# Attention block on one core: rows and maxima moved by other queues, sums inverted in another shape, the beginning in another order

**Trace summary.** How to read it: one execution, slowest core, us unless ns; L and a number is a source line. 1 busy time by engine, 2 the same in 40 slices (tenths; PEclk the granted TensorE clock), 3 DMA queues, 4 the chain that set the end, 5 groups by cost and what they waited for, 6 DMA issues and landing times.

```text
span 1175.1 us, 16047 instructions
## 1 busy us (share of the span) xinstructions
PE 969.1 (82%) x5168; PEld 412.6 (35%) x5168; DVE 842.2 (72%) x1452; ACT 653.1 (56%) x1266; POOL 222.1 (19%) x303
## 2 busy tenths in 40 slices
PE   6182788989989889998999879998967878898992
PEld 4041332334444244443444334444323223232321
DVE  4085786796677777778767776677858876988943
ACT  1000566564666657766576655765745555756790
POOL 2110332102221232214122032221311000010011
PEclk9685799897989999999899898999989887888996
DMA  8443037410111341014211143100342211111021
GB/s 271 115 122 124 3 79 231 93 25 11 44 53 52 76 97 24 16 25 112 67 37 28 48 108 78 25 8 19 78 107 52 68 45 35 25 42 25 12 37 27
DMA packets 43723, 74.77 MB, mean 64 GB/s; under 512 B 13205, under 2 KB 20759, under 8 KB 42007
## 3 DMA queue, kind: packets, MB, share of 16 engines
q1 hardware_dynamic: 37014, 70.97, 24.2%
q10 hardware_dynamic: 6628, 2.77, 0.9%
HBM read 37.51 MB, written 28.47 MB: 56 GB/s over the span
## 4 chain that ended last, share of the span: by engine, by line
PE 49%; DMA 13%; DVE 13%; issue 9%; ACT 7%; SPq 4%; POOL 3%; ACTq 1%; POOLq 0%; DVEq 0%
PE acc L739 14%; DMA max_rows<-mT 9%; PE single L723 9%; PE single L709 9%; DVE mx L1043 6%; ACT prob L853 5%; PE single L777 4%; PE single L764 4%; PE single L683 3%; DVE osum L1065 2%; SPq L570 2%; DMA q_rows<-parts 2%; PE single L751 2%; PE single L695 2%; PE single L673 1%
## 5 line engine op out<-in xcount | busy, mean ns | idle before, releaser
L1043 DVE TENSOR_REDUCE mx<-single 128x1 f32<-128x512 f32 x1024 | 645.2, 684 | 246.0 <-PE single L709 240.8
L853 ACT ACTIVATE prob<-single 128x512 f32<-128x512 f32 x1024 | 539.6, 607 | 382.7 <-PE single L723 335.0
L709 PE MATMUL single<-ks,qs 49*128 49x512 f32 x1024 | 240.3, 464 | 107.0 <-ACT prob L853 65.7
L723 PE MATMUL single<-qs,ks 51*128 51x512 f32 x1024 | 259.9, 507 | 58.5 <-DVE mx L1043 41.9
L739 PE MATMUL acc<-prob,va 128*17 128x512 f32 x2048 | 293.2, 646 | 2.8 <-ACT oraw L860 1.5
L723 PEld LDWEIGHTS single<-qs,ks 51*128 51x128 f32 x1024 | 102.6, 196 | 369.4 <-issue 131.9
L709 PEld LDWEIGHTS single<-ks,qs 49*128 49x128 f32 x1024 | 106.2, 201 | 179.8 <-ACT prob L853 106.2
L1065 DVE RECIPROCAL osum<-osum 128x512 f32<-128x512 f32 x16 | 53.5, 3345 | 28.5 <-DMA osum<-oraw 28.5
L683 PE MATMUL single<-hT,wqkv 128*128 128x512 f32 x128 | 66.3, 652 | 2.5 <-ACT hT L814 2.4
L777 PE MATMUL single<-wfc,ge 128*128 128x256 f32 x256 | 64.8, 397 | 0.4
L739 PEld LDWEIGHTS acc<-prob,va 128*17 128x17 f32 x2048 | 34.5, 97 | 87.1 <-issue 53.1
(11 more groups left out here) (76 smaller groups left out, 509.5 us busy)
## 6 DMA issues: line engine op xcount, KB each, us to landing
ks<-k_rows SPq DMA_DIRECT2D x32, 408.0 KB
qs<-q_rows SPq DMA_DIRECT2D x64, 196.0 KB
q_rows<-parts SPq DMA_DIRECT2D x96, 128.0 KB, 2.8
k_rows<-parts SPq DMA_DIRECT2D x96, 128.0 KB, 2.4
oT<-oraw SPq DMA_DIRECT2D x128, 32.0 KB, 2.3
osum<-oraw SPq DMA_DIRECT2D x128, 32.0 KB, 2.5
xs<-in_x SPq DMA_DIRECT2D x4, 512.0 KB, 11.0
out<-xn SPq DMA_DIRECT2D x16, 128.0 KB, 1.8
```

Source lines behind the costliest of these rows:

```text
L709: mm = pe.matmul(to[t], qs[g][rows, h, qt * P:(qt + 1) * P], ks[g][rows, h, kh * 512:(kh + 1) * 512], start=True, stop=True)
L723: mm = pe.matmul(to[t], ks[g][rows, h, s * P:(s + 1) * P], qs[g][rows, h, :], start=True, stop=True)
L853: act.activation(prob[:, step % DEEP, h * TILES + t, :], banks(e)[t], ACT.Exp).then_inc(exp_done, 1)
L1043: dve.tensor_reduce(mx[:, item(u, i) % 2, t, h * TQ + qt, kh:kh + 1], banks(e)[t], AX.X, ALU.max).then_inc(mx_out, 1)
```

**Starting point.**

| what | before |
|---|---|
| time, median of 3 (lowest to highest) | 1168.41 us (1167.92 to 1176.93) |
| profiled execution: its own time, its span | 1177.03 us, 1175.1 us |
| granted TensorE clock, mean | 0.903 |
| PE busy | 969.1 us (82%) |
| DVE busy | 842.2 us (72%) |
| ACT busy | 653.1 us (56%) |
| POOL busy | 222.1 us (19%) |
| first `sm` scores, first `st` scores | 61.0 us, 116.0 us after the start |

**Task.**

```python
# layer 0
mod = silu(c) @ ada_w.T + ada_b              # six shifts, scales and gates
h = modulate(layernorm(x), shift_msa, scale_msa)
attn = where(mask, q @ k.T * HD ** -0.5, -1e9)   # mask = pad[q] & pad[k]
x = x + gate_msa * ((softmax(attn) @ v) @ proj_w.T + proj_b)
h = modulate(layernorm(x), shift_mlp, scale_mlp)
x = x + gate_mlp * (gelu(h @ fc1_w.T + fc1_b) @ fc2_w.T + fc2_b)
# layer 1: h = gamma * LN(x) + beta, gamma and beta linear in c
out = (softmax(q @ k.T) / D ** 0.5) @ v @ Wp.T + bp
h1 = out + x
result = gamma * LN(h1) + beta + h1
```

**Patch.** Rows: the mask's row and the rows of ones leave the transfers of q and k, which are now of 48 rows. Ones are set by GpSimd in SBUF once; the mask's row is loaded into each slot separately, and not at all for units without a mask. Maxima: `mput` is issued by SyncE instead of ScalarE and stands two steps behind `mstore` instead of one; LEAD is 15 instead of 13. Sums: a DMA lays each item's sums out as 128x16, VectorE inverts these (`orec`), a DMA stores them to DRAM and another spreads them (`oput`); the multiplication comes an item later, and the projections may start at step 12 instead of 6. Beginning: 14 and 30 products with the identity are added on TensorE, ScalarE issues half of the first three stores, the larger modulation weights and the second half of x are loaded after the first keys and queries, and several jobs of the first unit move among the first steps.

```diff
-LATE = DEEP + 3
-LEAD = 13
+LATE = 12
+LEAD = 15
+WARM = (14, 30)
+QR = QW // CW
...
-        return [("mstore", *e[1:]) for e in max_rows(step)] + [("mput", *e[1:]) for e in max_rows(step - 1)]
+        return [("mstore", *e[1:]) for e in max_rows(step)] + [("mput", *e[1:]) for e in max_rows(step - 2)]
...
+    add("qk", 0, 4)
     add("qk", 0, 0)
-    add("qk", 0, 4)
     for cc in range(CC):
         add("lnT", 0, 0, 1, cc)
-    plan.append(("mask",))
+    plan += [("second", 4), ("second", 0)]
     add("qk", 0, 5)
-    plan += [("kload", 0, 0), ("qload", 0, 0), ("kload", 0, 1), ("qload", 0, 1)]
-    add("mod", 1)
-    add("qk", 0, 2)
-    add("qk", 0, 6)
-    add("qk", 0, 7)
-    plan += [("kload", 0, 2), ("qload", 0, 2), ("kload", 0, 3), ("qload", 0, 3)]
-    side = [e for n in range(2) for b in range(B) for _, es in job("rows", n, b) for e in es]
+    plan.append(("second", 5))
+    plan += [("warm", 1), ("kload", 0, 0), ("qload", 0, 0), ("kload", 0, 1), ("qload", 0, 1), ("mask",)]
+    side = [e for j in (6, 7, 2) for _, es in job("qk", 0, j) for e in es]
+    side += [("kload", 0, 2), ("qload", 0, 2), ("kload", 0, 3), ("qload", 0, 3)]
+    side += [e for tp in range(4) for _, es in job("v", 0, tp) for e in es]
+    side += [e for _, es in job("mod", 1) for e in es]
+    side += [e for n in range(2) for b in range(B) for _, es in job("rows", n, b) for e in es]
     side += [e for j in (1, 3) for _, es in job("qk", 0, j) for e in es]
-    side += [e for tp in range(4) for _, es in job("v", 0, tp) for e in es]
...
-        if now > 2 * KT and s == DEEP + 1 and now // KT % 2 == 0:
-            pu, pi = divmod(now // KT - 1, ITEMS)
+        if now > KT and s == KT - 2:
+            plan.append(("orec", *divmod(now // KT - 1, ITEMS)))
+        if now > KT and s == KT - 1:
+            plan.append(("oput", *divmod(now // KT - 1, ITEMS)))
+        if now > 2 * KT and s == 3 and now // KT % 2 == 1:
+            pu, pi = divmod(now // KT - 2, ITEMS)
             plan.append(("onorm", pu, *divmod(pi // 2, CC)))
...
-            def set_rows():
-                sp.wait_ge(mask_done, 1)
+            def store_mask():
+                sp.wait_ge(mask_done, 2)
                 sp.dma_start(mask_rows, mk).then_inc(mask_stored, 16)
-                sp.wait_ge(mask_stored, 16)
-                for b in range(B):
-                    sp.dma_start(k_rows[b, :, ROW_MASK, :, :], mask_rows[b:b + 1, 1:2, :].to_broadcast([GROUPS, HG, N])).then_inc(mask_set, 16)
...
             def load_keys(u, g):
...
-                    sp.dma_start(kd[g][t * HALF:t * HALF + ROWS, :, :].rearrange("p h n -> p (h n)"),
+                    sp.dma_start(kd[g][t * HALF:t * HALF + ROW_MASK, :, :].rearrange("p h n -> p (h n)"),
                                  k_rows[u % 2, g, :, t * PAIRS:(t + 1) * PAIRS, :].rearrange("r h n -> r (h n)")).then_inc(k_loaded[g], 16)
+                if u <= B:
+                    sp.wait_ge(mask_stored, 16)
+                    sp.dma_start(kd[g][ROW_MASK:P:HALF, :, :], mask_rows[u:u + 1, 1:2, :].to_broadcast([TILES, PAIRS, N])).then_inc(k_loaded[g], 16)
...
+            def put_maxima(u, i):
+                n = item(u, i)
+                k = n % 2
+                sp.wait_ge(mrow_stored[k], 16 * (n // 2 + 1))
+                for t in range(TILES):
+                    row_ = t * HALF + ROW_MAX
...
+                    sp.dma_start(dst, src).then_inc(mrow_in[k], 16)
...
                 for h in range(HG):
+                    sums = bass.AP(oraw, (h * CW + HD) * wide + n % 2 * QW, [[wide, 1], [QR, CW], [1, QR]])
+                    sp.dma_start(rec[h * CW:(h + 1) * CW, n % 2, :], sums).then_inc(sums_in[n % 2], 16)
+                for h in range(HG):
                     d = slice(at + h * HD, at + (h + 1) * HD)
...
+            def spread_sums(u, i):
...
+                sp.wait_ge(rec_done, n + 1)
+                sp.dma_start(sum_rows[k].rearrange("h (p q) -> (h p) q", p=CW), rec[:, k, :]).then_inc(rec_stored[k], 16)
+                sp.wait_ge(rec_stored[k], 16 * (n // 2 + 1))
+                src = sum_rows[k].rearrange("h (o q) -> h o q", o=1).to_broadcast([HG, HD, QW])
+                sp.dma_start(osum[at:at + HALF, n // 2 % 2, :], src).then_inc(sums_out[n % 4], 16)
...
+            def warm(e):
...
+                for _ in range(WARM[e[1]]):
+                    mm = pe.matmul(acc[:, 0:P], idf[:, :], idf[:, :], start=True, stop=True)
...
-            def mput(e):
-                n = item(e[1], e[2])
-                k = n % 2
-                act.wait_ge(mrow_stored[k], 16 * (n // 2 + 1))
...
+            def second(j):
...
+                for block_, part in enumerate((Q_ROWS, K_ROWS)[j // 4]):
...
+                    act.dma_start(dst.rearrange("d h n -> (d h) n"), parts[HALF:P, k, part, :].bitcast(F32)).then_inc(stored[k], 16)
...
-            def onorm(e):
-                n = counts[e] - 1
-                for k in range(2):
-                    dve.wait_ge(o_copied[k], 16 * 2 * HG * (n + 1))
-                dve.reciprocal(osum[:, n % 2, :], osum[:, n % 2, :]).then_inc(osum_done, 1)
+            def orec(e):
+                n = item(e[1], e[2])
+                k = n % 2
+                dve.wait_ge(sums_in[k], 16 * HG * (n // 2 + 1))
+                dve.reciprocal(rec[:, k, :], rec[:, k, :]).then_inc(rec_done, 1)
...
+            def ones(g):
+                pool.memset(ks[g][:, :, :].bitcast(F32), 1.0).then_inc(ones_set[g], 1)
```

More of the change, by code:

```diff
@@ L51 @@
 ROWS = ROW_MAX + PARTS
+SHARED = ((0, 4), (0, 0), (0, 5))
 STORES = 16 * len(Q_ROWS) * 2
@@ L170, in put_max @@
     def put_max(step):
-        return [("mstore", *e[1:]) for e in max_rows(step)] + [("mput", *e[1:]) for e in max_rows(step - 1)]
-    plan += [("stats", 0, 0, 0), ("silu",), ("stats", 0, 0, 1), ("xn", 0, 0, 0)]
+        return [("mstore", *e[1:]) for e in max_rows(step)] + [("mput", *e[1:]) for e in max_rows(step - 2)]
+    plan += [("warm", 0), ("stats", 0, 0, 0), ("silu",), ("stats", 0, 0, 1), ("xn", 0, 0, 0)]
     add("mod", 0)
@@ L178, in schedule @@
         add("lnT", 0, 0, 0, cc)
-    plan += [("quarter",), ("xn", 0, 0, 1)]
+    plan.append(("xn", 0, 0, 1))
+    add("qk", 0, 4)
     add("qk", 0, 0)
-    add("qk", 0, 4)
     for cc in range(CC):
         add("lnT", 0, 0, 1, cc)
-    plan.append(("mask",))
+    plan += [("second", 4), ("second", 0)]
     add("qk", 0, 5)
-    plan += [("kload", 0, 0), ("qload", 0, 0), ("kload", 0, 1), ("qload", 0, 1)]
-    add("mod", 1)
-    add("qk", 0, 2)
-    add("qk", 0, 6)
-    add("qk", 0, 7)
-    plan += [("kload", 0, 2), ("qload", 0, 2), ("kload", 0, 3), ("qload", 0, 3)]
-    side = [e for n in range(2) for b in range(B) for _, es in job("rows", n, b) for e in es]
+    plan.append(("second", 5))
[5 more added lines that the diff above has]
+    side += [e for n in range(2) for b in range(B) for _, es in job("rows", n, b) for e in es]
     side += [e for j in (1, 3) for _, es in job("qk", 0, j) for e in es]
-    side += [e for tp in range(4) for _, es in job("v", 0, tp) for e in es]
     room = -(-len(side) // LEAD)
@@ L263, in schedule @@
     plan += [("pv", last, ITEMS - 1, s) for s in range(KT + 1 - DEEP, KT)] + [("evac", last, ITEMS - 1)]
-    plan += [("ocopy", last, ITEMS - 1), ("onorm", last, QH - 1, CC - 1)]
+    plan += [("ocopy", last, ITEMS - 1), ("orec", last, ITEMS - 1), ("oput", last, ITEMS - 1), ("onorm", last, QH - 1, CC - 1)]
     plan += [e for x in front(last, 1) if x is not GAP for e in x[1]]
@@ L340, in build @@
         counts[e] = seen[e[0]]
[L342 to L343 removed]
+    q_rows = nc.dram_tensor("q_rows", (2, QH, GROUPS, ROW_MASK, HG, QW), F32, kind="Internal").ap()
+    k_rows = nc.dram_tensor("k_rows", (2, GROUPS, ROW_MASK, HG, N), F32, kind="Internal").ap()
     max_rows = nc.dram_tensor("max_rows", (2, PARTS * HG * TQ, P), F32, kind="Internal").ap()
+    sum_rows = nc.dram_tensor("sum_rows", (2, HG, QW), F32, kind="Internal").ap()
     mask_rows = nc.dram_tensor("mask_rows", (3, 2, N), F32, kind="Internal").ap()
@@ L373, in build @@
         mpart = sb("mpart", [P, 2, TILES, PARTS, PAIRS * TQ], F32R)
-        mT = sb("mT", [P, 2, PARTS * HG * TQ])
+        mT = sb("mT", [P, PARTS * HG * TQ])
         oraw = sb("oraw", [P, 2, QW])
         osum = sb("osum", [P, 2, QW])
+        rec = sb("rec", [P, 2, QR])
         oT = sb("oT", [P, CC, N])
@@ L424, in build @@
         mask_done = sem("mask_done")
+        mask_stored = sem("mask_stored")
+        ones_set = [sem(f"ones_set{i}") for i in range(SLOTS)]
+        quarter_done = sem("quarter_done")
+        warmed = sem("warmed")
         acc_cleared = sem("acc_cleared")
-        mask_stored = sem("mask_stored")
-        mask_set = sem("mask_set")
         modulation_done = sem("modulation_done")
@@ L449, in build @@
         mT_done = sem("mT_done")
-        o_copied = [sem(f"o_copied{i}") for i in range(2)]
-        osum_done = sem("osum_done")
+        o_copied = [sem(f"o_copied{i}") for i in range(4)]
```

(129 more changed lines are left out.)

27 lines of the change are left out of this document (9 added, 18 removed).

**Estimate beforehand.** The prediction took TensorE to bound the middle and DMA to be the path in the beginning. It credited 50 us and 22 us: 1168 - 50 - 22 = 1096 us, range 1062 to 1135.

**Effect.** Run time went down by 8.0%.

The changed kernel takes 1079.71 us (median of 4 runs, 1076.38 to 1081.57) against 1172.67 us (now the median of 4): a ratio of 0.9205 (95% interval 0.9149 to 0.9260), 93 us less.

What follows compares the result with a forecast made beforehand.

Steps and rivals of the forecast that it cites:

- ScalarE waits 47.4 us ... these issues move to SyncE: Middle: ScalarE's wait for the stored maxima goes as SyncE issues their way back; shares the 50 us credit with the reciprocals.
- The prediction's own danger: SyncE, issuing in order, holds the maxima's way back: 32 items, each 2.7 us late, cost 86 us, about 1182 us; slower 0.04.
- two more steps of lead hide part of the store: Beginning: two more steps hide part of the first maxima's 14.4 us store and 5.3 us return, costing two steps of maxima.
- Each a hole in the stream of maxima: Middle: VectorE's sixteen reciprocals of 3.3 us, 53.5 us in all, and 28.5 us waiting for input should nearly vanish on 128x16.
- The term of the middle: Over 256 steps, 50 us credited of TensorE's 108 us of idle time, since TensorE bounds the stretch.
- The beginning: Path is DMA; first maxima's scores start some 18 us earlier, two more steps of lead; 22 us credited in all.
- The end: Last stretch: four issues in a row traded for two more DMA hops; left as it is, no gain credited.

**Why the prediction was right, and where its reasons were not.**

The forecast was 1096 us (1062 to 1135); 1079.7 us was measured. The direction and the range hold. Of the reasons one holds, two were wrong, and the largest cause was not among them: that the time came out near the forecast is in part luck.

- **The main cause of the measured gain is the number of rows in the loads of q and k.** With each load of 51 or 49 rows cut into 48 and the rest, and nothing else changed, the kernel before took 1107.3 us, by the ratio 61 us less (0.9475, 0.9382 to 0.9567). In its profiled execution 23 us of that lie ahead of the first scores for the exponentials and 43 us in the middle. In the trace of before such a load ended in 6 us with a DMA share of 0.19, as much as three engines of sixteen, and the 16 KB store of the maxima issued beside it landed after 14.5 us. At the same place with the loads cut, the share was about 1 and the store had landed within 2.5 us. The prediction named the smaller transfers nowhere; it read the slow store as a given.
- **Wrong step: "ScalarE waits 47.4 us ... these issues move to SyncE".** The wait was seen rightly and its reason wrongly. The issues alone, moved to SyncE in the kernel before, gave 1182.7 us and no gain (ratio 1.017, 0.993 to 1.041): ScalarE's wait was gone, and TensorE waited 38 us in the middle for the same rows, which it had not done before. In the changed kernel with the issue put back on ScalarE the time was 1064.2 us, 15 us below the changed kernel by the medians and 6 us by the ratios. The changed kernel with the wide reciprocals took 1123.0 us with the issue on SyncE and 1112.2 us with it on ScalarE. All three pairs point the same way, though no single pair is clear of its interval. The prediction's own danger, SyncE taking its issues in order, is what the rows then show: TensorE waits 17.1 us for rows that SyncE puts back late. The move has cost something like 6 to 15 us where 86 us was feared.
- **Wrong step: two more steps of lead hide part of the store.** Lead 15 and two steps put into the kernel before left its first scores for the exponentials where they were (115.6 us, 116.0 before) and made the whole slower: 1200.6 us, ratio 1.025 (1.010 to 1.039). Lead 13 and one step put into the changed kernel (with ScalarE issuing) changed 1064.2 to 1071.1 us, within the intervals.
- **Right, and sized too small: the reciprocals.** "Each a hole in the stream of maxima" holds. With the sums' part undone, that is with the sixteen reciprocals of 3.34 us put back, the changed kernel took 1123.0 us, 43 us more by the medians and 53 by the ratios; with the issue on ScalarE the same edit took 1064.2 to 1112.2 us, 48 us more. VectorE had been relieved of 46 us. The prediction gave 50 us for this and ScalarE's wait together, as a share of TensorE's idle time.
- **The term of the middle was sized by the wrong measure.** It was 50 us and measured 78.5 us. Idle time did fall by 40 us, near what was credited. But a stall costs more than its idle time: TensorE's busy time fell by another 38 us for nearly the same matmuls (4940 and 4930), as the mean granted clock of the middle went from 0.92 to 0.96. At one load of 51 rows the trace of before shows it: after 6 us without work TensorE ran at 0.50 (1.2 GHz) for 4 us and at 0.52 for 4 more, and was back at 1.00 (2.4 GHz) after that. The sum had no term for that. The same is seen in reverse with the wide reciprocals: of the 43 us that the middle lost, 17 were idle time (81.6 to 98.5 us) and 26 busy time, at a clock of 0.93.
- **The beginning: 22 us forecast, 17.5 us measured, in part for another reason.** The first scores for the maxima did come 18 us earlier (61.0 to 43.0 us), as forecast. But cutting the loads alone brought the first scores for the exponentials from 116.0 to 93.4 us, earlier than the changed kernel's 98.5. What the changed kernel loses there is mostly SyncE's order: with the way back on ScalarE these scores came at 92.7 us, and with lead 13 besides at 90.5 us. The chain of the changed kernel's beginning has six stores of q (92.57 to 96.27 us) right before the rows are put back (start us, us, what).

```profile
95.67 0.60 SPq L572
...
96.32 0.45 SPq L618
...
96.81 1.70 DMA qs<-max_rows
...
98.55 0.80 PE single L758 x2
```

- **The end** was left as it was, and so it stayed: from the last scores to the end 31.5 us in both.

The parts were measured in different surroundings and don't add: 61 us (rows) and 43 to 53 us (sums), less 6 to 15 us (SyncE), stand beside 93 us. What the later projections, the matmuls with the identity, the rows of ones kept in SBUF, the other order of the beginning and the second queue for the first stores are worth by themselves was not tried.

**What to carry to other kernels.**

When a small DMA is slow, look at the DMA share in the stretch ahead of it. Here a share that stood at 0.19, 3/16, with every engine of the core idle was a large transfer on few engines, and cutting it to 48 rows was worth 61 us, where moving the wait to another queue or asking earlier gained nothing. A wait that the profile puts on an engine is no proof that the engine is the trouble; find out whether the awaited thing comes sooner once the engine is free of it. And where TensorE bounds a stretch, look at the granted clock behind each stall before a removed stall is priced: here 40 us less of idle time came with 38 us less of busy time in the middle.

**What the runs showed of the hardware that was not expected.**

- A store of 16 KB issued by ScalarE at the same time as SyncE's loads of 51 and 49 rows landed after as much as 14.5 us (5.8 to 14.5 us in the ten places of the middle where the chain runs through it, 14.2 to 16.1 us in nine with lead 15). Beside loads of 48 rows the chain runs through it twice, for 5.6 and 6.7 us, or not at all. A queue of its own did not keep it apart; the Trainium skill, page "DMA: Bandwidth & Descriptors", section "Issuing engines are not separate DMA queues", says that DMAs of all issuing engines run on the same 16, and these traces agree.
- A reciprocal on VectorE took 3344 ns on 128x512 and 243 ns on 128x16, while the maximum over 128x512 took 683 ns: a thirty-second of the elements per partition took a fourteenth of the time, and the wide one cost some five times a maximum.
- The mean granted clock of the profiled executions went with the stalls that other engines and the loads cause: 0.903 before, 0.932 with the loads cut alone, 0.941 changed, 0.914 changed with the wide reciprocals.
